# The gated convolution of a graph network: core sums kept in three PSUM slots, or moved to SBUF with two PSUM slots

## The edit

- The add of the gathered rows no longer writes back into PSUM. It reads the core sum from PSUM and writes `z`, two slots in SBUF (behind the sums in `wide_room`). Abs and softplus read `z`.
- The gate is written to its own SBUF tile `gt`, of one slot, instead of the PSUM slot; the message reads it there. The gate waits for the message before.
- The core sums have two PSUM slots instead of three, and a slot is free once the add has read it, not once the message is made.
- The PSUM tiles of the transposed edges and of the scattered sums have two slots each instead of one; their waits reach one batch further back.

```diff
+        z = wide[:, N:N + 2 * PQ * W].rearrange("p (k q f) -> p k q f", k=2, q=PQ)
+        gt = sb("gate", [128, PQ, D])
-        CORES = 3
-        p_e = pb("edge_t_psum", [128, PQ * 128])
-        p_z = pb("gate_core_psum", [128, CORES, 2, 512])
-        p_a = pb("gate_sum_psum", [128, 512])
+        p_e = pb("edge_t_psum", [128, 2, PQ * 128])
+        p_z = pb("gate_core_psum", [128, 2, 2, 512])
+        p_a = pb("gate_sum_psum", [128, 2, 512])
@@ tensor: transposes(b)
-                if b >= 1:
-                    pe.wait_ge(s_et, b)
+                if b >= 2:
+                    pe.wait_ge(s_et, b - 1)
@@ tensor: core(b)
-                if b >= CORES:
-                    pe.wait_ge(s_msg, b - CORES + 1)
+                if b >= 2:
+                    pe.wait_ge(s_zr, b - 1)
@@ tensor: scatter(b)
-                if b >= 1:
-                    pe.wait_ge(s_O, PQ * b)
+                if b >= 2:
+                    pe.wait_ge(s_O, PQ * (b - 1))
@@ scalar: gate(b) and Abs
-                nc.scalar.activation(gate_of(b), sp_[:, :, 0:D], ACT.Exp, scale=-1.0).then_inc(s_gt, 1)
+                if b >= 1:
+                    act.wait_ge(s_msg, b)
+                nc.scalar.activation(gt[:, :, :], sp_[:, :, 0:D], ACT.Exp, scale=-1.0).then_inc(s_gt, 1)
-                nc.scalar.activation(lg[:, b % 2, :, :], core_of(b), ACT.Abs).then_inc(s_ab, 1)
+                nc.scalar.activation(lg[:, b % 2, :, :], z[:, b % 2, :, :], ACT.Abs).then_inc(s_ab, 1)
@@ vector: add(b), softplus(b), message(b), merge(b)
-                vec.tensor_tensor(core_of(b), core_of(b), xj[:, b % 4, :, :], ALU.add).then_inc(s_zr, 1)
+                if b >= 2:
+                    dve.wait_ge(s_sp, b - 1)
+                vec.tensor_tensor(z[:, b % 2, :, :], p_z[:, b % 2, :, :].rearrange("p a (b f) -> p (a b) f", b=2), xj[:, b % 4, :, :], ALU.add).then_inc(s_zr, 1)
-                vec.scalar_tensor_tensor(sp_[:, :, :], core_of(b), 0.0, lg[:, b % 2, :, :], ALU.max, ALU.add).then_inc(s_sp, 1)
+                vec.scalar_tensor_tensor(sp_[:, :, :], z[:, b % 2, :, :], 0.0, lg[:, b % 2, :, :], ALU.max, ALU.add).then_inc(s_sp, 1)
-                vec.tensor_tensor(msg[:, b % 2, :, :], gate_of(b), sp_[:, :, D:W], ALU.mult).then_inc(s_msg, 1)
+                vec.tensor_tensor(msg[:, b % 2, :, :], gt[:, :, :], sp_[:, :, D:W], ALU.mult).then_inc(s_msg, 1)
-                    vec.tensor_tensor(o, o, p_a[:, q * T:(q + 1) * T], ALU.add).then_inc(s_O, 1)
+                    vec.tensor_tensor(o, o, p_a[:, b % 2, q * T:(q + 1) * T], ALU.add).then_inc(s_O, 1)
```

More of the change, by code:

```diff
@@ L2198, in transposes @@
                 pe.wait_ge(s_e[b % 4], 16 * PQ * (b // 4 + 1))
-                if b >= 1:
-                    pe.wait_ge(s_et, b)
+                if b >= 2:
+                    pe.wait_ge(s_et, b - 1)
                 for q in range(PQ):
-                    m = nc.tensor.transpose(p_e[:, q * 128:(q + 1) * 128], e_n[:, b % 4, q, :], c["ident"][:, :])
+                    m = nc.tensor.transpose(p_e[:, b % 2, q * 128:(q + 1) * 128], e_n[:, b % 4, q, :], c["ident"][:, :])
                 m.then_inc(s_eT, 1)
@@ L2208, in core @@
                 pe.wait_ge(s_oht, b + 1)
-                if b >= CORES:
-                    pe.wait_ge(s_msg, b - CORES + 1)
+                if b >= 2:
+                    pe.wait_ge(s_zr, b - 1)
                 for q in range(PQ):
-                    o = p_z[:, b % CORES, q // 2, (q % 2) * W:(q % 2 + 1) * W]
+                    o = p_z[:, b % 2, q // 2, (q % 2) * W:(q % 2 + 1) * W]
                     nc.tensor.matmul(o, e_t[:, b % 2, q * 128:(q + 1) * 128], we[:, :], start=True, stop=False)
@@ L2220, in scatter @@
                 pe.wait_ge(s_msg, b + 1)
-                if b >= 1:
-                    pe.wait_ge(s_O, PQ * b)
+                if b >= 2:
+                    pe.wait_ge(s_O, PQ * (b - 1))
                 for q in range(PQ):
-                    m = nc.tensor.matmul(p_a[:, q * T:(q + 1) * T], msg[:, b % 2, q, :], oh[:, b % 4, q, :], start=True, stop=True)
+                    m = nc.tensor.matmul(p_a[:, b % 2, q * T:(q + 1) * T], msg[:, b % 2, q, :], oh[:, b % 4, q, :], start=True, stop=True)
                 m.then_inc(s_A, 1)
@@ L2246, in copy_edges @@
                     act.wait_ge(s_z, b - 1)
-                nc.scalar.copy(e_t[:, b % 2, :], p_e[:, :]).then_inc(s_et, 1)
+                nc.scalar.copy(e_t[:, b % 2, :], p_e[:, b % 2, :]).then_inc(s_et, 1)
             def gate(b):
                 act.wait_ge(s_sp, b + 1)
-                nc.scalar.activation(gate_of(b), sp_[:, :, 0:D], ACT.Exp, scale=-1.0).then_inc(s_gt, 1)
+                if b >= 1:
+                    act.wait_ge(s_msg, b)
+                nc.scalar.activation(gt[:, :, :], sp_[:, :, 0:D], ACT.Exp, scale=-1.0).then_inc(s_gt, 1)
             copy_edges(0)
```

## The computation

```python
def _L2_gnn_ref(x, edge_index, edge_attr, W_f, b_f, W_s, b_s):
    src, dst = edge_index[0], edge_index[1]
    z = jnp.concatenate([x[dst], x[src], edge_attr], axis=-1)
    gate = jax.nn.sigmoid(z @ W_f + b_f)
    core = jax.nn.softplus(z @ W_s + b_s)
    msg = gate * core
    agg = jax.ops.segment_sum(msg, dst, num_segments=x.shape[0])
    return x + agg
```

## Baseline

| | |
|---|---|
| median of three runs | 3414.0 us |
| the profiled execution's own time | 3414.0 us |
| its span | 3412.3 us |
| gated convolution, first gather issue to last message | 1374.7 to about 1941 us |
| 1500 to 1600 us: PE, DVE, ACT, POOL busy | 90.8, 90.5, 77.9, 76.5 us |
| 1500 to 1600 us: granted TensorE clock | 1.00 |
| attention's gathers, issue to landing (median) | 3.1 us |

### One profiled run, no edit

The page is one execution under the profiler, slowest core; times in us unless marked ns, Lnnn a source line. Parts: engine busy times, 40 slices in busy tenths (PEclk is TensorE's granted clock), DMA queues, the critical chain, the costliest instruction groups (busy, mean ns, idle before and its releaser), DMA issues. The chain is left out here.

```text
span 3412.3 us, 47939 instructions
## 1 busy us (share of the span) xinstructions
PE 3147.9 (92%) x13945; PEld 2059.7 (60%) x13945; DVE 1344.7 (39%) x3224; ACT 1376.9 (40%) x2450; POOL 874.8 (26%) x935
## 2 busy tenths in 40 slices
PE   5888999968999997699999799999999999999998
PEld 4775555547888885577777555555555555555554
DVE  6991110125666666699999710101100000000012
ACT  4870000224455555677777622222322222222233
POOL 2010000037777760677777300000000000000000
PEclk8998999976787877899999899999999999999999
DMA  2556667623333320666666466666666667766674
GB/s 65 205 206 253 274 285 301 267 62 79 85 81 79 80 66 30 175 182 183 178 178 178 149 262 279 275 285 282 281 286 273 277 281 295 296 271 279 285 297 171
DMA packets 163351, 709.63 MB, mean 208 GB/s; under 512 B 36428, under 2 KB 129483, under 8 KB 150056
## 3 DMA queue, kind: packets, MB, share of 16 engines
q1 hardware_dynamic: 125964, 619.72, 46.2%
q0 software_dynamic: 33920, 84.12, 10.2%
q10 hardware_dynamic: 3224, 2.75, 0.3%
HBM read 658.10 MB, written 48.07 MB: 207 GB/s over the span
## 5 line engine op out<-in xcount | busy, mean ns | idle before, releaser
L1363 PE MATMUL deep_out_psum<-deep_adjacency,deep_scaled_nodes 125*128 125x450 f32 (+1 forms) x1750 | 669.7, 537 | 0.0
L1363 PE MATMUL deep_out_psum<-deep_adjacency,deep_scaled_nodes_odd 125*128 125x450 f32 (+1 forms) x1750 | 669.7, 537 | 0.0
L1601 POOL DMA_INDIRECT source_rows<-gat_source_rows,pair_src x416 | 410.1, 986 | 579.1 <-POOLq L62 452.6
L1363 PEld LDWEIGHTS deep_out_psum<-deep_adjacency,deep_scaled_nodes_odd 125*128 125x128 f32 x1750 | 328.7, 189 | 311.6 <-issue 311.6
L1363 PEld LDWEIGHTS deep_out_psum<-deep_adjacency,deep_scaled_nodes 125*128 125x128 f32 x1750 | 328.4, 189 | 310.4 <-issue 310.4
L2168 POOL DMA_INDIRECT near_room<-gate_source_rows,pair_src x416 | 410.8, 987 | 233.4 <-issue 125.9
L2213 PE MATMUL gate_core_psum<-edge_weights,edge_features_t 128*128 128x256 f32 x832 | 259.2, 393 | 47.6 <-ACT edge_features_t L2247 46.7
L1421 ACT ACTIVATE deep_squares<-deep_aggregate,deep_vectors 128x450 f32<-128x450 f32 (+1 forms) x70 | 46.7, 668 | 618.1 <-DVE deep_aggregate L1488 618.1
L1363 PE MATMUL gcn_out_psum<-adjacency_columns,gcn_scaled_nodes 125*128 125x450 f32 (+1 forms) x700 | 268.2, 538 | 0.0
L1499 DVE SCALAR_TENSOR_TENSOR deep_normed<-deep_aggregate,deep_vectors,deep_squares 128x450 f32<-128x450 f32 (+1 forms) x70 | 47.9, 684 | 531.7 <-ACT deep_squares L1429 531.7
L2215 PE MATMUL gate_core_psum<-gate_target_rows,gate_node_onehot_t 125*128 x1248 | 205.8, 273 | 0.0
(11 more groups left out here) (404 smaller groups left out, 4561.8 us busy)
## 6 DMA issues: line engine op xcount, KB each, us to landing
deep_adjacency<-adjacency SPq DMA_DIRECT2D x69, 5625.0 KB, 16.3
adjacency_columns<-adjacency SPq DMA_DIRECT2D x19, 5625.0 KB, 16.1
adjacency<-adjacency_columns SPq DMA_DIRECT2D x7, 5625.0 KB, 17.6
edge_features<-in_edge_attr_dram SPq DMA_DIRECT2D x416, 64.0 KB
att_node_rows<-pair_dst_rows SPq DMA_DIRECT2D x104, 125.0 KB
gate_node_rows<-pair_dst_rows SPq DMA_DIRECT2D x104, 125.0 KB
source_rows<-gat_source_rows,pair_src POOLq DMA_INDIRECT x416, 3.1
near_room<-gate_source_rows,pair_src POOLq DMA_INDIRECT x416
```

The costliest lines, as they stand in the source:

```text
L1363: m = nc.tensor.matmul(op[:, n % 2, 0:cols], h[l % 2][:, s, :], ring[0:T, n % 2, s, 0:cols], start=s == 0, stop=s == NS - 1)
L1601: pool.indirect_dma_start(xj[:, b % HOLD, q, :], None, d["h_r"], bass.IndirectOffsetOnAxis(ap=c["pair_src"][:, b * PQ + q:b * PQ + q + 1], ...
```

## Measured

Run time went up by 0.75%.

The kernel after takes 3441.05 us (median) against 3413.85 us before, both measured on the same chip: 27 us more, a ratio of 1.0075 with a 95% interval of 1.006 to 1.009. It is slower. One of its seven executions took 16116 us, for a reason that no trace shows; the other six lie between 3437.8 and 3443.1 us. The profiled execution of the kernel after is shorter than these: its span is 3430.5 us, theirs are 3436 to 3441. So the profile shows 18 us of the loss, against a span of 3412.3 us before.

The account below looks back on a forecast made before the run. The prediction took a 5.19 us batch loop as the bound, with GpSimd almost without room. Blocked issues gave about +65 us, +53 after hiding, or near nothing in step; it took +36, so 3450 us, range 3412 to 3490.

Parts of the forecast that it names:

- The cause: Gated convolution: softplus and message, with no PSUM input left, join the one-hot compare in blocking GpSimd's gather issues; slower, chance 0.72.
- The reading of the hold: GpSimd: an issue starting 0.12 us into the one-hot compare takes 1.37 us, ending its delay with it; the next takes 0.95.
- The loop itself: Gated convolution: the loop from scatter to the next core stays near 5.19 us a batch; the doubled banks release nothing.
- The lead: Gathers in the gated convolution are issued some 15 us ahead of their add, which hides about 12 us of delay.
- the sum of squares: GpSimd issues at random phase: one loses the sum of squares over twice the period; P = 5.8, about +65 us.
- its case for no loss: GpSimd falls into step behind the blocking operations' ends; four issues nearly fit in 5.2 us, and the time is 3413 us.
- the forecast's check of its rule: Kernel before, one-hot compare alone blocking: 0.67²/10.4 = 0.04 us lost an issue, said to be as seen.
- The named 3450 us: Whole kernel: a case taken between falling into step and random phase, +36 us.
- the case of no pattern: Gather issues at random phase: about +65 us over 104 batches, +53 us after what the early issue of gathers hides.
- the case of a perfect one: GpSimd in step behind the ends of the blocking operations: loss near nothing, the loop keeps its 5.19 us.

## Looking back

### Why the prediction was right, and where its sum was wrong

**The cause was right.** The forecast said that the change slows nothing that it touches, but turns softplus and message into operations with both inputs in SBUF, and that these hold up GpSimd's gather issues, which had almost no room. The kernel took 27 us more (3413.85 to 3441.05 us, ratio 1.0075, 1.006 to 1.009), inside the range of 3412 to 3490 us. The main cause: softplus and message, both with both inputs in SBUF, hold up GpSimd's gather issues until its lead is used up, and the adds then wait for gathers. It is shown from three sides. With both operands moved to SBUF and all PSUM slots and waits as before, the loss is there in full (3445.2 us, ratio 1.009). With the whole change but the gate in PSUM, so that message again has one PSUM input, it is gone (3413.6 us, ratio 0.9999; the transposed edges had one PSUM slot in both of these kernels). And with one gather in four left out, which gives GpSimd room, the changed kernel takes 3410.9 us although single issues still take up to 1.99 us.

**The reading of the hold was right.** The forecast read from one issue that a VectorE operation with both inputs in SBUF delays an issue until it has ended. A gather issue takes 0.95 us, or as long as it takes until the VectorE operation that it met has ended: 1.93 us for one that started 0.11 us into a softplus of 1.22 us, 1.15 us for one that started 0.34 us before the end of a message. This agrees with the Trainium skill, page "SBUF — State Buffer", section "Who interferes with whom", by which a VectorE instruction with two SBUF inputs contends with a GpSimd instruction that reads SBUF, as its second input comes through an interface that the two engines share. That the issue's held step is its read of the row indices is the natural reading, but no run here separates it.

**The loop itself was right.** The engines' common loop was to stay near 5.19 us a batch. ScalarE's Abs grew from 1.03 to 1.06 us and its gate from 0.60 to 0.63, and the doubled banks were to release nothing. In the first 30 batches of the changed kernel the adds keep 5.18 to 5.20 us, and with the gate alone put back into PSUM the changed kernel takes 3413.6 us, the time of before. So these costs lie in slack. That the doubled banks give nothing isn't shown to the last us: with both operands in SBUF and the slots of before, the kernel took 3445.2 us, 4 us more than with the doubled ones.

**The lead was right.** Gathers were to be issued some 15 us ahead of their adds, and 12 us of that was to hide delays. The issues now stretch over 569.3 us instead of 536.7, 32.6 us more, and the adds over 556.0 us instead of 534.8, 21.2 us more, so 11 us were hidden. The time from the last issue of a batch to its add shrank from 12.1 us to about 4; at 3 to 4 us the gathers land too late. The adds then went from 5.19 us to 5.35 to 5.65 us apart.

**The step that failed is the sum of squares.** It put each issue at a random place in the batch, so that an issue loses the square of each blocking VectorE operation's length over twice the period: 5.8 us for four issues, and by the same rule 5.67 us with softplus alone as the new blocker. Measured were 5.49 us (4 x 1.372) in the changed kernel, no loss at all with the sums alone moved to SBUF, which makes softplus the only new blocker (3412.2 us, ratio 0.9995), and none with the gate alone moved there, which does it for message (3415.0 us, ratio 1.0004). Over 416 issues the rule makes about 53 us for softplus, 17 for message and 16 for the one-hot compare, which had both inputs in SBUF before the change already, 86 in all; the trace has 30.2, 18.9 and 0.9, and 50.3 with the 0.4 of issues that met none.

The issues are not at random places: GpSimd, a little faster than the loop (5.0 us for four issues, batches of 5.18), slides forward until one issue in most batches meets the end of a blocking operation, which holds it back by the 0.17 us a batch that it gains. The forecast had this as its case for no loss, and it holds with softplus alone: the lead, the time from the last issue of a batch to its add, stays at 11.8 to 12.5 us. It nearly holds with message alone, where the lead falls from 13.0 to 9.2 us between batch 3 and batch 93 and hides the rest. It holds in the kernel before too, with the one-hot compare, where the issues lose 17.2 us in all and the lead stays at 13.0 to 14.3 us. So the forecast's check of its rule, 0.04 us an issue before, as seen, was luck: issues in step lose what the loop leaves them, 5.19 less 5.0 us a batch or 0.05 us an issue, and this comes near 0.04 without having to do with a square.

The two blockers together break the step. In the kernel after, 101 issues meet message and lose 0.19 us each, 18.9 us in all, which takes up the room that GpSimd has in 104 batches (0.18 us each); softplus's 30.2 us come on top. The phases give a reason. Counted from softplus's end, issues 1.25 us apart reach their step at 0, 1.25, 2.50 and 3.75 us; the next softplus starts at 5.17 - 1.22 = 3.95, so with softplus alone they clear it by 0.2 us. Message runs from 0.76 to 1.44 us after softplus's end, catches the one at 1.25 and puts it at 1.44 or so; the fourth then comes at about 3.95, just where softplus starts. A batch that is a little short puts it inside, at a price of 0.9 to 1.0 us in most cases: most softplus starts were 4.8 to 5.6 us apart already before. The changed kernel has 23 issues that lost over 0.6 us, 20 of softplus's 30 us, and the kernel before has none. This account of the phases is argued from the timelines and from those counts; no run shifted message by itself to test it.

**The named 3450 us** was chosen between the case of no pattern (+53 us) and the case of a perfect one (0); no sum gave its +36 us. The measured +27 us lies between the two as well, and that it comes near is luck.

### What to carry to other kernels

Moving an operand from PSUM to SBUF can leave every instruction as long as it was and still slow another engine: count the VectorE operations with two SBUF inputs that run beside GpSimd's gathers, and ask how much room GpSimd has (here 4 x 1.25 = 5.0 us in batches of 5.19). An engine that runs ahead hides a slowdown until its lead is used up, so look at the distance between issue and use over the stage, and not at the mean. And delays from two sources need not add: softplus's alone were absorbed by the engines' step, message's alone by the step and some of the lead, and both together cost 27 us. Last, a rule that fits the kernel before may fit by chance: ask what else would give the same number.

### What the runs showed of the hardware

- VectorE's time for these operations doesn't depend on the side that the operand comes from: softplus takes 1.22 us with its first input in PSUM or in SBUF, message 0.68 us, the add 1.22 to 1.23 us with its output in either. ScalarE is slower on SBUF: Abs over 1024 columns takes 1.06 us reading SBUF instead of 1.03 reading PSUM, the gate's Exp over 512 columns 0.63 us writing SBUF instead of 0.60 writing PSUM.
- Where these operations and an issue meet, GpSimd is the one that waits: with 23 issues held by over 0.6 us, softplus's mean stays at 1.22 us. One VectorE operation does wait for GpSimd: in the kernel before, the bf16 compare of 512 columns that makes the transposed one-hot takes 0.34 us in the median, but 0.39 to 0.59 us in 26 of its 104 runs. These started 0.47 to 0.67 us into an issue and ended 0.11 to 0.12 us after it.
- Two engines that meet once a batch fall into step by the hold itself, with no semaphore between them: with the sums alone in SBUF the lead stayed at 11.8 to 12.5 us from batch 3 to 93, and in the kernel before at 13.0 to 14.3 us from batch 3 to 83.
